# Wavelet mix: synthesis in runs of four pairs, splits, scaling and sums over two banks, low parts of the mix all on GpSimd

**Trace summary.** One profiled execution on the slowest core, in us unless ns is written; L12 is line 12 of the kernel. 1 busy time (PEld: TensorE's weight loads), 2 busy tenths in 40 slices (PEclk: granted clock), 3 DMA queues, 4 the chain that ended last, 5 costly groups with the idle time before them and its releaser, 6 DMA issues.

```text
span 282.6 us, 6262 instructions; the slowest of 8 cores (278.5 to 282.6 us)
## 1 busy us (share of the span) xinstructions
PE 272.2 (96%) x2300; PEld 211.9 (75%) x2300; DVE 244.9 (87%) x345; ACT 122.6 (43%) x211; POOL 234.2 (83%) x186
## 2 busy tenths in 40 slices
PE   7689999999999999999999999999999999999992
PEld 3366878778787877878787787878778787877870
DVE  1417999999998999999999999999999998999883
ACT  3153463544536345453534545353444535342330
POOL 2286999997999799979997999979997999795550
PEclk9958999999999999999999999999999999999997
DMA  6899999999999999999999999999999994232138
GB/s 119 262 355 336 344 348 394 300 347 369 289 319 356 325 310 311 364 303 299 328 339 275 343 352 305 306 350 330 292 307 372 300 370 177 117 148 114 67 151 267
DMA packets 12982, 82.39 MB, mean 292 GB/s; under 512 B 2063, under 2 KB 2200, under 8 KB 3224
## 3 DMA queue, kind: packets, MB, share of 16 engines
q1 hardware_dynamic: 8496, 55.58, 64.0%
q10 hardware_dynamic: 4392, 26.38, 23.0%
q0 software_dynamic: 64, 0.03, 0.1%
HBM read 54.72 MB, written 27.26 MB: 290 GB/s over the span
## 4 chain that ended last, share of the span: by engine, by line
PE 92%; DMA 3%; DVE 2%; issue 1%; SPq 0%; ACT 0%
PE rec_ps L343 38%; PE coefs_ps L326 12%; PE coefs_ps L335 9%; PE coefs_ps L328 9%; PE proj_ps L373 8%; PE proj_ps L375 8%; PE proj_ps L382 8%; DMA x_sb<-x_in 3%; DVE xt_sb L496 1%; DVE coefs_sb L472 0%; SPq L262 0%; DVE rec_lo L464 0%; ACT x_hi L425 0%; DVE scale_sb L505 0%; DVE x_lo L456 0%
## 5 line engine op out<-in xcount | busy, mean ns | idle before, releaser
L292 POOL TENSOR_TENSOR x_lo<-x_sb,x_hi 128x512 fp32r<-128x512 f32 x102 | 136.2, 1360 | 9.6 <-ACT x_hi L425 9.6
L433 ACT ACTIVATE rec_hi<-rec_sb 128x512 fp32r<-128x512 f32 x104 | 65.9, 634 | 137.3 <-DVE rec_sb L488 135.7
L302 POOL TENSOR_TENSOR rec_lo<-rec_sb,rec_hi 128x512 fp32r<-128x512 f32 x78 | 100.0, 1297 | 30.0 <-ACT rec_hi L433 30.0
L343 PEld LDWEIGHTS rec_ps<-synthesis_sb,coefs_sb 40*128 40x128 f32 (+1 forms) x1664 | 100.5, 189 | 20.0 <-issue 16.8
L343 PE MATMUL rec_ps<-synthesis_sb,coefs_sb 40*128 40x130 f32 (+3 forms) x1664 | 110.4, 279 | 0.9 <-DVE coefs_sb L472 0.9
L488 DVE SCALAR_TENSOR_TENSOR rec_sb<-xt_sb,fine_sb,rec_ps 128x512 f32<-128x512 f32 x104 | 76.0, 743 | 11.8 <-PE rec_ps L343 7.0
L472 DVE TENSOR_TENSOR coefs_sb<-coefs_ps,scale_sb 105x512 f32<-105x512 f32 x104 | 70.2, 688 | 11.6 <-PE coefs_ps L335 8.1
L496 DVE SCALAR_TENSOR_TENSOR xt_sb<-proj_ps,bias_sb,xt_sb 128x512 f32<-128x512 f32 x104 | 74.1, 748 | 0.6
L425 ACT ACTIVATE x_hi<-x_sb 128x512 fp32r<-128x512 f32 x104 | 59.4, 617 | 10.8 <-DMA x_sb<-x_in 7.3
L326 PE MATMUL coefs_ps<-x_hi,analysis_lo 128*105 128x512 f32 x104 | 47.3, 454 | 2.2 <-DVE coefs_sb L472 2.2
L335 PE MATMUL coefs_ps<-x_lo,analysis_hi 128*105 128x512 f32 x104 | 42.5, 408 | 0.0
(11 more groups left out here) (16 smaller groups left out, 17.8 us busy)
## 6 DMA issues: line engine op xcount, KB each, us to landing
xt_sb<-xt_in SPq DMA_DIRECT2D x26, 1024.0 KB, 15.2
x_sb<-x_in SPq DMA_DIRECT2D x25, 1024.0 KB, 11.6
out<-xt_sb ACTq DMA_DIRECT2D x25, 1024.0 KB, 11.1
x_sb<-x_in SPq DMA_DIRECT2D x4, 256.0 KB, 5.7
out<-xt_sb SPq DMA_DIRECT2D x4, 256.0 KB, 4.4
synthesis_sb<-synthesis_m ACTq DMA_DIRECT2D x1, 53.3 KB, 9.3
analysis_sb<-analysis_m ACTq DMA_DIRECT2D x1, 52.5 KB, 4.0
w_sb<-w_t POOLq DMA_DIRECT2D x2, 16.0 KB, 8.6
```

Source lines behind the costliest of these rows:

```text
L292: nc.gpsimd.tensor_tensor(x_lo[:, i, :], x_sb[:, g % X_SLOTS, w, :], x_hi[:, i, :].bitcast(fp32), ALU.subtract).then_inc(x_lo_by_pool, 1)
L302: nc.gpsimd.tensor_tensor(rec_lo[:, i, :], rec_sb[:, i, :], rec_hi[:, i, :].bitcast(fp32), ALU.subtract).then_inc(rec_lo_by_pool, 1)
L343: return nc.tensor.matmul(rec_ps[:, m % REC_BANKS, begin:end], coefs_sb[rows, g % COEF_SETS, w, p * PAIR:(p + 1) * PAIR], synthesis_sb[row ...
```

**Starting point.**

| what | value |
|---|---|
| time, median of 3 runs | 285.16 us |
| profiled execution: its own time, and its span | 284.5 us, 282.6 us (slowest core) |
| PE busy | 272.2 us, 96% of the span, 2300 instructions |
| DVE busy | 244.9 us, 87%, 345 instructions |
| ACT busy | 122.6 us, 43%, 211 instructions |
| POOL busy | 234.2 us, 83%, 186 instructions |
| chain that ended last | PE 92%; DMA 3%; DVE 2%; issue 1% |
| DVE second low parts (line 464) | 26 of them, mean 1051 ns, 27.3 us busy |
| POOL second low parts (line 302) | 78 of them, mean 1297 ns |
| POOL first low parts (line 292) | 102 of them, mean 1360 ns |
| granted TensorE clock, 40 to 260 us | 1.00 |

**Task.**

```python
def reference(x, component_weights, proj_w, proj_b):     # x: (8, 512, 207, 64)
    sig = x.transpose(0, 2, 3, 1).reshape(-1, T)         # each node and channel is a signal over time
    a, details = sig, []
    for _ in range(3):                                   # three levels of an 8-tap wavelet
        a, d = _dwt(a)
        details.append(d)
    coeffs = [a] + details[::-1]
    enh = [c.reshape(-1, D, m) * w[i][None, :, None] for i, c in enumerate(coeffs)]
    rec = enh[0]
    for d in enh[1:]:
        rec = _idwt(rec[:, :d.shape[-1]], d)
    xr = rec.reshape(B, N, D, T).transpose(0, 3, 1, 2)
    return x + xr @ proj_w.T + proj_b
```

**Change tried.** It makes these changes together:

- The synthesis runs over the four pairs of a group at once, in 16 slots (pair, window). In every slot the first half of that slot is followed by the second half of the slot five places earlier. Waits for the scaled coefficients are per two windows.
- Between two syntheses TensorE does two analyses, two projections, two analyses, two projections.
- From the fifth window on, ScalarE's high part and the low part of x cover two windows (1024 columns) in one instruction. VectorE scales two banks in one instruction and adds up two banks in one.
- All low parts of the mix but the very last are made by GpSimd. The last one is mixed into PSUM and split from there.
- Split buffers 6 to 8, mix buffers 4 to 6, x-by-channel buffers 7 to 6.
- At the start: small tables in one array, the projection matrix in one piece, the first windows from an array of their own, group 1 in two halves, a small ScalarE copy ahead of the first real one, 4 warm-up matmuls instead of 6. At the end: the last two groups are stored by halves.

```diff
-BATCH = 2
+SKEW = WINDOWS + 1
+SLOTS_OF_BATCH = PAIRS * WINDOWS
+DUO = 2
-XT_SLOTS = 7
-SPLIT_SETS = 6
-REC_SETS = 4
-WARM_UP = 6
+XT_SLOTS = 6
+SPLIT_SETS = 8
+REC_SETS = 6
+WARM_UP = 4
+UNITS = [(n, 1) for n in range(WINDOWS)] + [(n, DUO) for n in range(WINDOWS, STEPS, DUO)]
 def vector_splits_rec(n):
-    return n % PAIRS == PAIRS - 1
+    return n == STEPS - 1
...
             def analyse(n):
-                if n >= COEF_BANKS:
-                    pe.wait_ge(scaled, n - COEF_BANKS + 1)
+                if n >= DUO:
+                    pe.wait_ge(scaled, n // DUO)
...
-            def synthesise(b):
-                for i in range(BATCH):
-                    m, before = BATCH * b + i, BATCH * b + i - HALF_LAG
-                    for w in range(WINDOWS):
...
+                if which == 1 and w == 0:
+                    pe.wait_ge(half_synthesised, m + 1)
...
+            def synthesise(g):
+                for slot in slots_of(g):
+                    if slot < STEPS * WINDOWS:
+                        half(0, slot)
+                    if slot >= SKEW:
+                        half(1, slot - SKEW)
 
             def project(n):
-                if n >= PROJ_BANKS:
-                    pe.wait_ge(summed, n - PROJ_BANKS + 1)
+                if n >= DUO:
+                    pe.wait_ge(summed, n // DUO)
...
-            for b in range(BATCHES + 2):
-                if b <= BATCHES:
-                    synthesise(b)
-                for n in analyses_of(b):
-                    analyse(n)
...
-                for n in pairs_of(b, PROJ_LAG):
-                    project(n)
+            for g in range(GROUPS):
+                synthesise(g)
...
+                for window, pair in zip_longest(windows_of(g), projections_of(g)):
+                    if window is not None:
+                        for n in range(window, window + DUO):
+                            analyse(n)
+                    if pair is not None:
+                        for n in range(pair, pair + DUO):
+                            project(n)
...
             def scale(n):
                 g, w = n // WINDOWS, n % WINDOWS
-                dve.wait_ge(analysed, n + 1)
+                dve.wait_ge(analysed, n + DUO)
...
-            def add_up(n):
-                g, p = n // PAIRS, n % PAIRS
-                dve.wait_ge(projected, n + 1)
-                x = xt_sb[:, g % XT_SLOTS, p, :]
+            def add_up(n, count=DUO):
+                g, p, bank = n // PAIRS, n % PAIRS, n % DUO
+                dve.wait_ge(projected, n + count)
+                x = xt_sb[:, g % XT_SLOTS, p:p + count, :]
```

More of the change, by code:

```diff
@@ L1 @@
 from contextlib import ExitStack
+from itertools import zip_longest
 from concourse import mybir
@@ L42 @@
 GROUP = GROUP_NODES * CHANNELS
+FINE_COL = 2 * CHANNELS
+BIAS_COL = FINE_COL + 1
+TABLE_COLS = BIAS_COL + 1
 GROUPS = -(-NODES // GROUP_NODES)
@@ L46, with unit_of, x_lows, slots_of @@
 STEPS = GROUPS * WINDOWS
-BATCH = 2
[L52 to L56, removed]
+SKEW = WINDOWS + 1
+SLOTS_OF_BATCH = PAIRS * WINDOWS
+DUO = 2
 X_SLOTS = 4
-XT_SLOTS = 7
-X_BEFORE_XT = 3
-SPLIT_SETS = 6
-COEF_BANKS = 2
+XT_SLOTS = 6
+SPLIT_SETS = 8
 COEF_SETS = 3
 REC_BANKS = 4
-REC_SETS = 4
-PROJ_BANKS = 2
-WARM_UP = 6
[L70 to L87, removed]
+REC_SETS = 6
+WARM_UP = 4
+UNITS = [(n, 1) for n in range(WINDOWS)] + [(n, DUO) for n in range(WINDOWS, STEPS, DUO)]
+VECTOR_UNITS = (1, 3, 5)
+HALVES_STORED = 2 * PAIRS // DUO
+def unit_of(n):
+    return n if n < WINDOWS else WINDOWS + (n - WINDOWS) // DUO
+def x_lows(units):
+    by_vector = sum(u < units for u in VECTOR_UNITS)
+    return units - by_vector, by_vector
+def slots_of(g):
+    return range(g * SLOTS_OF_BATCH, (g + 1) * SLOTS_OF_BATCH + (SKEW if g == LAST else 0))
+def windows_of(g):
+    first, end = {0: (4, 8), 1: (8, 14)}.get(g, (4 * g + 6, 4 * g + 10))
+    return range(first, min(end, STEPS), DUO)
+def units_of(g):
+    return range(unit_of(4 * g + 10), unit_of(4 * g + 14)) if 4 * g + 14 <= STEPS else range(
+        min(unit_of(4 * g + 10), len(UNITS)), len(UNITS))
+def mixes_of(g):
+    return range(max(4 * g - 2, 0), STEPS if g == LAST else 4 * g + 2)
+def projections_of(g):
+    return range(max(4 * g - 2, 0), STEPS if g == LAST else 4 * g + 2, DUO)
 def vector_splits_rec(n):
-    return n % PAIRS == PAIRS - 1
-def x_lows(n):
-    by_vector = sum(m < n for m in VECTOR_X_LOW)
-    return n - by_vector, by_vector
+    return n == STEPS - 1
 def rec_lows(n):
@@ L225, in wavelet_mix @@
         x_loaded = [sem(f"x_loaded{s}") for s in range(X_SLOTS)]
+        second_loaded = [sem(f"second_loaded{half}") for half in range(WINDOWS // DUO)]
         xt_loaded = [sem(f"xt_loaded{s}") for s in range(XT_SLOTS)]
         stored = [sem(f"stored{s}") for s in range(XT_SLOTS)]
-        hi_made = sem("hi_made")
+        end_stored = sem("end_stored")
+        x_hi_made = sem("x_hi_made")
         x_lo_by_pool = sem("x_lo_by_pool")
@@ L261, in _ @@
             for w in range(WINDOWS):
[L262 to L272, removed]
+                sp.dma_start(x_sb[:, 0, w, :], x_first[w]).then_inc(first_loaded[w], 16)
@@ new lines, in _ @@
+            for half in range(WINDOWS // DUO):
+                rows = slice(half * DUO, (half + 1) * DUO)
+                sp.dma_start(x_sb[:, 1, rows, :], x_in[1, :, rows, :]).then_inc(second_loaded[half], 16)
+            load_xt(0)
+            for g in range(2, GROUPS + 1):
+                if g < GROUPS:
+                    load_x(g)
+                load_xt(g - 1)
+            for half in range(HALVES_STORED):
+                g, p = GROUPS - 2 + half // (PAIRS // DUO), half % (PAIRS // DUO) * DUO
+                if half < HALVES_STORED - 1:
+                    sp.wait_ge(summed, (g * PAIRS + p) // DUO + 1)
+                    sp.dma_start(out_end[half], xt_sb[:, g % XT_SLOTS, p:p + DUO, :]).then_inc(end_stored, 16)
+                else:
+                    for i in range(DUO):
+                        sp.wait_ge(summed, (g * PAIRS + p) // DUO + 1 + i)
+                        sp.dma_start(out_end[half, :, i, :], xt_sb[:, g % XT_SLOTS, p + i, :]).then_inc(
+                            end_stored, 16)
@@ L274, in _ @@
             for s in range(XT_SLOTS):
-                dmas = len(range(s, GROUPS, XT_SLOTS)) + (PAIRS - 1 if s == LAST % XT_SLOTS else 0)
-                sp.wait_ge(stored[s], dmas * 16)
+                sp.wait_ge(stored[s], len(range(s, GROUPS - 2, XT_SLOTS)) * 16)
+            sp.wait_ge(end_stored, (HALVES_STORED - 1 + DUO) * 16)
         @block.gpsimd
         def _(pool):
[L280 to L283, removed]
@@ L285, in split_x @@
-            def split_x(n):
+            def split_x(u):
+                n, count = UNITS[u]
                 g, w, i = n // WINDOWS, n % WINDOWS, n % SPLIT_SETS
-                if n in VECTOR_X_LOW:
+                if u in VECTOR_UNITS:
                     return
[L289 to L292, removed]
+                pool.wait_ge(x_hi_made, u + 1)
+                if n + count > SPLIT_SETS:
+                    pool.wait_ge(analysed, n + count - SPLIT_SETS)
+                nc.gpsimd.tensor_tensor(x_lo[:, i:i + count, :], x_sb[:, g % X_SLOTS, w:w + count, :],
+                                        x_hi[:, i:i + count, :].bitcast(fp32),
@@ L303, in split_rec @@
                                         ALU.subtract).then_inc(rec_lo_by_pool, 1)
[L305 to L310, removed]
+            for u in range(unit_of(10)):
+                split_x(u)
+            for g in range(GROUPS):
+                units, mixes = units_of(g), mixes_of(g)
+                for u in units[:1]:
+                    split_x(u)
+                for n in mixes:
                     split_rec(n)
+                for u in units[1:]:
+                    split_x(u)
         @block.tensor
@@ L336, in analyse, with half @@
                                  skip_group_check=True).then_inc(analysed, 1)
-            def half(m, which, w):
+            def half(which, slot):
+                m, w = slot // WINDOWS, slot % WINDOWS
                 g, p = m // PAIRS, m % PAIRS
+                if which == 0 and w % DUO == 0:
+                    pe.wait_ge(scaled, (g * WINDOWS + w) // DUO + 1)
+                if which == 0 and w == 0 and m >= REC_BANKS:
+                    by_pool, by_vector = rec_lows(m - REC_BANKS + 1)
+                    if vector_splits_rec(m - REC_BANKS):
+                        pe.wait_ge(rec_lo_by_vector, by_vector)
+                    else:
+                        pe.wait_ge(mixed, m - REC_BANKS + 1)
+                if which == 1 and w == 0:
+                    pe.wait_ge(half_synthesised, m + 1)
                 rows = slice(HALF_AT[which], HALF_AT[which] + HALVES[which])
@@ L342, in half @@
                 begin, end = max(first, 0), min(first + REACH, TIME)
[L343 to L347, removed]
@@ L349, in synthesise @@
-            def synthesise(b):
-                for i in range(BATCH):
```

(148 more changed lines are left out.)

116 lines of the change are left out of this document (44 added, 72 removed).

**After the run.** Change in run time: +6.5%.

The changed kernel takes 303.51 us (median of 4 runs, 301.69 to 304.44) against 285.03 us before. The ratio is 1.065, with a 95% interval of 1.056 to 1.074. The prediction was 283.5 us in a range of 277 to 291, so the time lies outside it on the slow side.

The account below looks back on a forecast made before the run. TensorE was taken to bound the kernel. From 285.2 us, 4.3 for turns, 3 at the end and 1 at the start came off and 7 of new waiting was added: 283.9, stated as 283.5 us, range 277 to 291.

Parts of the forecast that it names:

- TensorE bounds the kernel, in a period of 9.90 us for four pairs: Steady part: TensorE is on the chain for 92% of the span, repeating every 4.95 us for two pairs.
- One turn less per group saves 0.18 us: First matmul after a synthesis, 0.41 us against 0.23, comes once per four pairs: about 4.3 us less over 24 groups.
- The two-bank scaling costs 0.3 us per group: Second analyses: about 1.7 us for scaling, handover and weight load, covered by 1.4 us of projections; some 7 us in all.
- the adding up has the same shape, but hides behind that wait: Projection banks: the two-bank adding up also makes TensorE wait, but behind the scaling's wait, so no cost was added.
- Waits at the pair boundaries of the synthesis and the full GpSimd add up to another 0.3 us: Strongest slow case: another 0.3 us per group, time about 290 us; slower by over 0.3% had chance 0.37.
- The end is 3 us shorter: After the last synthesis batch: 17.6 us of thin batches with analyses have fewer turns in runs of four pairs, 3 us less.
- The start may give 1 us: Start of the kernel, before the steady groups: 1 us less, with no reason given.
- GpSimd is level with TensorE, near 9.8 us, and not the bound: Steady part: GpSimd's eight low parts, 10.1 us per group less the wider instruction's saving, come level with TensorE.
- The second half of a pair, one slot behind its first, may cost up to 0.1 us a pair: Synthesis: starting one slot behind may cost up to 0.1 us a pair; nothing counted in the likeliest case.

**Why the prediction was wrong.**

**The main cause.** The scaling and the adding up over two PSUM banks. The changed kernel took 303.5 us; with both done one bank at a time again, and all else of the change kept, it took 283.0 us, against 285.1 for the kernel before beside it (ratio 0.995). A two-bank instruction can start only when TensorE has filled both banks, and gives neither back before it has ended. There are only two banks for coefficients and two for projections, so the overlap within a pair of banks is gone. VectorE saved work by it (two separate scalings take 1.40 us, one wide one 1.23), but VectorE's work was not the bound.

**Where the miss of 20 us lies.** The profiled spans grew by 19.0 us. By parts the sum had 1 us less at the start, 2.7 more in the steady part and 3 less at the end; measured were 9.4 more, 9.5 more and 0.1 more. So about half of the miss is the start, which the wide instructions do not explain. With one-bank instructions the start was still 7.5 us longer than before, the steady part 5.9 shorter and the end 3.5 shorter. That the kernel with one-bank instructions, at 283.0 us, came out near the predicted 283.5 is luck: its terms are others.

**"TensorE bounds the kernel, in a period of 9.90 us for four pairs" held** as the frame: before and after, the time is a number of periods on TensorE's chain plus a start and an end. After the change the period was 10.33 us, and 0.7 us of it are waits of TensorE for VectorE.

**"One turn less per group saves 0.18 us" held, and was small.** With the two-bank instructions undone the period was 9.62 us, 0.28 below 9.90. The 0.18 are the first matmul after a synthesis, 0.41 us instead of 0.23, once less; the synthesis of four pairs in one run was also a little shorter, 3.87 us against twice 1.98.

**"The two-bank scaling costs 0.3 us per group" priced only one wait.** That wait was near it: the first matmul of the second analyses takes 0.46 us instead of 0.23. But a late scaling also delays what stands behind it in VectorE's queue. With the adding up already back to one bank, the scaling put back as well took the period from 10.10 to 9.62 us: 0.48 us, of which 0.23 are this wait and 0.22 a shorter synthesis (4.09 to 3.87 us).

**The step that failed is "the adding up has the same shape, but hides behind that wait".** It looked for TensorE's next user of the projection banks. It did not follow VectorE's own queue, where four mixes stand behind the adding up. The mixes empty the synthesis banks, and there are four of those for a run of four pairs. The adding up of 1.28 us, begun only after the last projection, made the first mix start 1.24 us into the synthesis instead of 0.71. TensorE then stopped in the middle of the run: 4.24 us instead of 3.87, at full clock, in every period. With the adding up alone put back to one bank, the kernel took 295.2 us and the period was 10.10 us, so the adding up did not hide: it cost 0.23 us per period while the scaling was wide. With the scaling put back too, the period was 9.62. In all the two wide instructions cost 0.7 us per period, 15.4 us over 22 periods, where the sum had 0.3. How the 0.7 would divide in the other order is not shown, as the scaling alone was not put back.

**"Waits at the pair boundaries of the synthesis and the full GpSimd add up to another 0.3 us", the way to the slow side, was half seen.** There is a wait at a pair boundary, and with 0.37 us per period it is of that size. But it is a wait for VectorE's mix, not of a second half for its first, and GpSimd added none.

**"The end is 3 us shorter" failed for the same reason.** At the end nothing else is left to run, and TensorE waits out the whole wide adding up three times. One of them, in the chain of waits of the changed kernel:

```profile
292.09 1.29 DVE xt_sb L549
293.39 0.14 issue
293.52 0.47 PE proj_ps L405
```

That is 1.4 us each. From pair 96 on the changed kernel needed 26.8 us, as before (26.7); with the one-bank instructions it needed 23.2, which is 3.5 us less than before, where 3 were forecast. How much of it is the new order and how much the stores by halves was not tried.

**"The start may give 1 us" was wrong, by 10 us on the slowest core:** the synthesis of pair 8 began at 47.6 us instead of 38.2, and at 44.1 instead of 35.6 on the mean of the eight cores. The term had no reason beside it, and it is the second step that failed. One cause is shown. GpSimd works in program order, and the low parts of windows 8 to 11 stood ahead of the two that the first projections need, while ScalarE had queued the high parts of those windows behind pairs 0 and 1. GpSimd stood idle for 9.9 us, and TensorE was busy for only 5.3 of the 8 us from 24 to 32. Its granted clock was 0.97 from 28 to 32 us and 0.50 from 32 to 40, the lower of its two levels (1.2 of 2.4 GHz), so the next synthesis took 6.97 us instead of 4.2. With the low parts of pairs 0 and 1 made first, pair 8 began at 42.8 us (40.9 on the mean), the synthesis of pairs 4 to 7 on the slowest core ran at full clock in 4.2 us, and the kernel took 299.5 us (ratio to the kernel before 1.044 to 1.052, against 1.056 to 1.074 of the changed kernel). Moving only ScalarE's copies of windows 8 to 11 ahead gave 44.0 us (41.8 on the mean) and 301.1 us, a time that can't be told from the changed kernel's. The rest of the start is open: even with one-bank instructions pair 8 began at 45.7 us, and neither the fewer warm-up matmuls nor the order of the first loads was tried.

**"GpSimd is level with TensorE, near 9.8 us, and not the bound" held.** It is busy for 4.8 us with two wide low parts and 5.0 with four narrow ones in each period and idle for 0.6. With a quarter of the mix's low parts given back to VectorE the period stayed at 10.32 us. It leaves nothing in reserve, though: in the kernel with the 9.62 us period GpSimd had no idle time from 60 to 250 us, and the share of the DMA engines was 0.92 to 1.00.

**"The second half of a pair, one slot behind its first, may cost up to 0.1 us a pair" was needless.** With one-bank instructions the run of four pairs took 3.87 us at that distance, less than twice 1.98; two slots more, on top of the wide instructions, gave 302.7 us, no gain that can be told.

**What to carry to other kernels.**

A wide instruction over several PSUM banks starts when the last bank is full and frees the first one when it ends. With only as many banks as it covers, producer and consumer take turns: here 0.15 to 0.17 us saved per wide instruction stood against 0.7 us lost per period. Before merging instructions on an engine that is not the bound, follow its queue past the merged one, and ask which of its next instructions frees something that the bounding engine needs. At the start, look at the order on every in-order engine for work that waits for far input ahead of work that the first results need.

**What the runs showed of the hardware.**

The wide instructions do save a fixed part. Two scalings took 1.40 us and the wide one 1.23; two sums took 1.43 and the wide one 1.28. On GpSimd two low parts took 2.53 us in the kernel before and the wide one 2.39 on average. The Trainium skill, "VectorE: DVE Perf Modes", section "The TRN2 errata", has VectorE's cost as a fixed number of cycles per instruction plus one per element; the rows agree with that form, with about 0.15 to 0.17 us per instruction saved.

Unexpected was how long VectorE can be kept out by GpSimd. In the kernel with a quarter of the low parts back on VectorE, one instruction with both inputs in SBUF took 6.17 us, while GpSimd ran four in a row. The timeline of both engines:

```profile
34.59 6.17 DVE L545 TENSOR_TENSOR rec_lo<-rec_sb,rec_hi 128x512 fp32r<-128x512 f32 x1
...
34.14 3.78 POOL L335 TENSOR_TENSOR rec_lo<-rec_sb,rec_hi 128x512 fp32r<-128x512 f32 x3
37.86 2.36 POOL L324 TENSOR_TENSOR x_lo<-x_sb,x_hi 128x1024 fp32r<-128x1024 f32 x1
...
135.25 1.78 DVE L545 TENSOR_TENSOR rec_lo<-rec_sb,rec_hi 128x512 fp32r<-128x512 f32 x1
```

It ended at 40.76, after GpSimd's burst (40.22), and not between two of its instructions; in the steady part the same instruction took 1.78 us. With an input in PSUM it took 0.68. The Trainium skill, "SBUF — State Buffer", section "SBUF: two separate sides", says that such a VectorE instruction and one of GpSimd exclude each other, and that whichever starts first holds the ports for its whole length. The exclusion agrees with the rows; but a wait for one instruction of GpSimd would have been 2.4 us at most, and 6.17 us, which ended only behind the burst, is more than that and its own length. So here VectorE did not get in between two instructions of GpSimd; why not, no run shows.
